# Group norm, shift and blur: twelve tiles held on chip, twelve loads before twelve stores, tables first on the load queue

**Profile.** The page is one execution under the profiler, slowest core; times in us unless marked ns, Lnnn a source line. Parts: engine busy times, 40 slices in busy tenths (PEclk is TensorE's granted clock), DMA queues, the critical chain, the costliest instruction groups (busy, mean ns, idle before and its releaser), DMA issues.

```text
span 155.8 us, 1007 instructions; the slowest of 8 cores (152.7 to 155.8 us)
## 1 busy us (share of the span) xinstructions
PE 49.0 (31%) x296; PEld 31.2 (20%) x296; DVE 118.8 (76%) x202; ACT 79.1 (51%) x68; POOL 0.2 (0%) x4
## 2 busy tenths in 40 slices
PE   0000000310031401499999336999404100000000
PEld 0000000210031401454443325555204100000000
DVE  2007899996999669999999999999997699980000
ACT  3001300008999999959999999679403343000000
POOL 0000000000000000000000000000000000000000
PEclk9999999999999999999999955699955555555555
DMA  4999999999999999999999989999999999999971
GB/s 114 261 270 338 338 337 337 360 341 320 349 366 324 353 337 349 349 341 400 391 257 223 328 278 435 362 353 351 353 349 374 345 341 349 345 337 339 358 271 55
DMA packets 3755, 50.54 MB, mean 324 GB/s; under 512 B 545, under 2 KB 674, under 8 KB 674
## 3 DMA queue, kind: packets, MB, share of 16 engines
q1 hardware_dynamic: 3456, 50.33, 95.1%
q10 hardware_dynamic: 290, 0.10, 0.3%
HBM read 25.27 MB, written 25.17 MB: 324 GB/s over the span
## 4 chain that ended last, share of the span: by engine, by line
DVE 67%; issue 11%; DMA 7%; ACT 4%; DVEq 0%; ACTq 0%
DVE tiles L671 18%; DVE pieces L573 14%; DVE tiles L667 12%; DVE work L652 8%; DMA work<-plan_row 7%; DVE work L646 7%; ACT work L444 3%; DVE mask L558 1%; DVE mean_var L580 1%; ACT shift L431 1%; DVE apart L603 1%; DVE scale L612 1%; DVE apart L600 1%; DVE var_i L605 0%; DVE nmean_g L598 0%
## 5 line engine op out<-in xcount | busy, mean ns | idle before, releaser
L418 ACT ACTIVATE unread<-tiles,nmean_i 128x4096 fp8e4<-128x4096 f32 x7 | 26.0, 3708 | 0.2
L671 DVE SCALAR_TENSOR_TENSOR tiles<-work,ratio,tiles 128x1568 f32<-128x1568 f32 (+13 forms) x20 | 25.1, 1254 | 0.5
L411 ACT ACTIVATE unread<-tiles 128x4096 fp8e4<-128x4096 f32 x7 | 25.2, 3606 | 0.2
L573 DVE BATCH_NORM_STATS2 pieces<-tiles 128x6 f32<-128x512 f32 x40 | 24.4, 677 | 0.0
L312 PE MATMUL nmean_ps<-nmean_i,mask 128*64 128x1 f32 x112 | 8.4, 222 | 48.7 <-DVE m_i L585 31.7
L312 PEld LDWEIGHTS nmean_ps<-nmean_i,mask 128*64 128x64 f32 x112 | 8.0, 180 | 49.5 <-DVE m_i L585 31.7
L444 ACT ACTIVATE work<-tiles,shift,scale 128x1536 f32<-128x1536 f32 (+7 forms) x12 | 17.5, 1456 | 0.4
L646 DVE SCALAR_TENSOR_TENSOR work<-work,ratio 128x1568 f32<-128x1568 f32 (+6 forms) x10 | 12.8, 1280 | 6.3 <-ACT work L444 5.9
L312 PE MATMUL var_ps<-var_i,mask 128*64 128x1 f32 x112 | 8.6, 244 | 27.3 <-DVE var_i L605 20.6
L424 ACT ACTIVATE std<-var_ps,tapsum_eps,tapsum 128x1 f32<-128x1 f32 x12 | 4.1, 341 | 23.9 <-PE var_ps L312 23.8
L312 PEld LDWEIGHTS var_ps<-var_i,mask 128*64 128x64 f32 x112 | 7.7, 210 | 28.8 <-DVE var_i L605 21.1
(11 more groups left out here) (40 smaller groups left out, 28.2 us busy)
## 6 DMA issues: line engine op xcount, KB each, us to landing
tiles<-x SPq DMA_DIRECT2D x12, 2048.0 KB, 36.6
out<-tiles SPq DMA_DIRECT2D x12, 2048.0 KB, 15.3
spare<-identity ACTq DMA_DIRECT2D x1, 64.0 KB, 17.6
table<-tables ACTq DMA_DIRECT2D x1, 36.0 KB
work<-plan_row ACTq DMA_DIRECT2D x1, 0.6 KB
```

Of the source, the lines that this page charges most:

```text
L411: nc.scalar.activation(unread[:], tiles[:, slot(t), :], ACT.Identity, scale=-1.0 / HW, accum_out=nmean_i[:, t:t + 1], saturate=False).then ...
L418: nc.scalar.activation(unread[:], tiles[:, slot(t), :], ACT.Square, bias=nmean_i[:, t:t + 1], accum_out=m2_i[:, t:t + 1], saturate=False). ...
L573: nc.vector.bn_stats(pieces[:, i, :], pieces_of(t)[:, i, :]).then_inc(pieces_done, 1)
L671: ins = nc.vector.scalar_tensor_tensor(y, b, ratio[:, (tap + 1) // 2, 2 * t + 1:2 * t + 2], y, ALU.mult, ALU.add)
```

**Timings so far.**

| | before |
|---|---|
| time, median of 3 runs | 157.33 us (157.14 to 157.71) |
| time of the profiled execution | 157.63 us |
| span of its slowest core (others 152.7 to 155.6) | 155.8 us |
| busy VectorE / ScalarE / TensorE | 118.8 / 79.1 / 49.0 us |
| bytes moved, mean rate | 50.54 MB, 324 GB/s |
| SyncE's queue (all loads of x and all stores), share of 16 DMA engines | 95.1% |
| ScalarE's queue (tables, plan row, identity) | 290 packets, 0.10 MB, 0.3% |
| load of x, issue to landing | 36.6 us median, 2 MB each |
| store, issue to landing | 15.3 us median, 2 MB each |

**Computes.**

```python
def _gn(v, G=32, eps=1e-5):                      # 12 channels a group
    g = v.reshape(B_, G, C_ // G, H_, W_)
    m, s = mean(g, axis=(2, 3, 4)), var(g, axis=(2, 3, 4))
    return ((g - m) / sqrt(s + eps)).reshape(v.shape)

def conv(inp, offset):
    off_round = round(offset)
    out = displace(inp, off_round)               # whole pixels, zeros from outside
    frac = offset - off_round
    dx, dy = field_x + frac[:, 0], field_y + frac[:, 1]
    kern = exp(-(dx * dx + dy * dy) / (2.0 * 0.5 ** 2))   # 3 x 3 a position
    kern = kern / sum(kern)
    return depthwise_conv(out, kern, padding=1)

return x + conv(_gn(x), L0_conv_offset)
```

**Patch.** All twelve tiles have a slot of their own. SyncE's queue takes the tables first, then twelve loads, then twelve stores; ScalarE's queue starts with the plan row. The room comes from smaller work buffers. The normalised image of tiles 2 and 5 is made in thirds, with two thirds kept at a time, and the row taps of these tiles go by thirds too; diagonals are kept for one of these tiles at a time. The normalised tile 1 lies in the slot of the twelfth tile, so the twelfth load waits for the row taps of tile 1, and its row taps go to PSUM. The general path is changed to fit.

```diff
-SLOTS = 11
+SCRATCH = 256
+SLOTS = 12
-BUFFER = {0: 0, 1: 1, 2: 0, 4: 1, 5: 0, 3: 2, 7: 1, 8: 2, 9: 1, 10: 2, 6: 0, 11: 1}
+NORMALISE_ORDER = [(0, 0), (1, 0), (2, 0), (2, 1), (4, 0), (2, 2), (5, 0), (5, 1), (3, 0), (7, 0), (8, 0), (5, 2),
+                   (9, 0), (10, 0), (6, 0), (11, 0)]
+BEFORE = {4: 0, 5: 2, 3: 4, 7: 4, 8: 3, 9: 5, 10: 5, 6: 5, 11: 8}
+THIRDS = 3
...
         def slot(t):
 
-            return t if t < SLOTS else slot(STORE_ORDER[t - SLOTS])
+            return t
...
         def normed_flat(t):
 
-            at = sum(NORMED[:BUFFER[t]])
-            return work[:, at:at + 1 + (H - SHIFT[t][0]) * PITCH[t]]
+            if t == 1:
+                return tiles_room[:, LAST_SLOT:LAST_SLOT + normed_size(t)]
+            return work[:, NORMED_AT[t]:NORMED_AT[t] + normed_size(t)]
...
         def rowblur(t):
-            if t in TENSOR_ROWS:
+            if t in TENSOR_ROWS or t == 1:
                 return rowblur_ps[:].rearrange("p n y x -> p (n y) x")
-            return by_rows(work, sum(NORMED), t)
+            return by_rows(work, BLURRED_AT, t)
...
             def load(t):
-                if t >= SLOTS:
-
-                    sp.wait_ge(stored[STORE_ORDER[t - SLOTS]], 16)
+                if t == TILES - 1:
+
+                    sp.wait_ge(last_slot_free, 1)
                 sp.dma_start(tiles[:, slot(t), :], x[t][:, 0:HW]).then_inc(loaded[t], 16)
...
-            for t in range(SLOTS):
+            sp.dma_start(table[:], tables).then_inc(table_in, 16)
+            for t in range(TILES):
                 load(t)
-            for t in STORE_ORDER[:2]:
-                store(t)
-            for t in range(SLOTS, TILES):
-                load(t)
-            for t in STORE_ORDER[2:]:
+            for t in STORE_ORDER:
                 store(t)
...
-                pe.wait_ge(diagonals_done, 2 * len(TENSOR_ROWS))
-                wait_normed(pe, t)
-                if n:
-
-                    wait_blurred(pe, TENSOR_ROWS[n - 1])
+                pe.wait_ge(diagonals_done, 2 * (n + 1))
+                wait_normed(pe, t, part)
+                wait_blurred(pe, TENSOR_ROWS[n - 1] if n else 1)
...
                 row_taps(2, 0)
                 row_taps(2, 1)
+                row_taps(2, 2)
...
                 row_taps(5, 0)
                 row_taps(5, 1)
+                row_taps(5, 2)
...
-            act.dma_start(table[:], tables).then_inc(table_in, 16)
             act.dma_start(row, plan_row).then_inc(table_in, 16)
             act.dma_start(diagonal[:, 0], identity).then_inc(diagonals_in, 16)
...
-                normalise(2)
+                normalise(2, 0)
+                normalise(2, 1)
                 root(4)
                 normalise(4)
                 mean_pass(7)
                 square_pass(7)
+                normalise(2, 2)
...
-                normalise(5)
+                normalise(5, 0)
+                normalise(5, 1)
...
                 root(8)
                 normalise(8)
+                normalise(5, 2)
...
+            def free_last_slot(t):
+
+                wait_rows(dve, t)
+                dve.sem_inc(last_slot_free, 1)
...
-                blur(1, {0: [(spread, 2)], 2: [(zero_edge, 4), (finish, 2)], 3: [(spread, 3)]})
+                blur(1, {0: [(spread, 2)], 1: [(free_last_slot, 1)], 2: [(finish, 2)], 3: [(spread, 3)]})
```

More of the change, by code:

```diff
@@ L111 @@
 assert NORM_ORDER == [t for r in range(len(ROUNDS)) for t in round_tiles(r)[1]] == EARLY_TILES + LAST_TILES
-assert NORM_ORDER[:TILES - SLOTS] == STORE_ORDER[:TILES - SLOTS]
+assert set(STORE_ORDER[:2]) == {0, 1} <= set(EARLY_TILES)
 def norm_shift_blur(nc, x, tables, plan_row, identity, out):
@@ L123, in norm_shift_blur, with normed_size, behind @@
     PITCH = [W - c + 1 for _, c in SHIFT]
-    NORMED = [1 + max((H - SHIFT[t][0]) * PITCH[t] for t in range(TILES) if BUFFER[t] == n)
-              for n in range(1 + max(BUFFER.values()))]
-    BLURRED = max((H - SHIFT[t][0]) * PITCH[t] for t in VECTOR_ROWS)
+    def normed_size(t):
+        rows = H - SHIFT[t][0]
+        return 1 + (2 * rows // THIRDS if t in TENSOR_ROWS else rows) * PITCH[t]
+    def behind(t):
+        return NORMED_AT[t] + normed_size(t) - 1
+    LAST_SLOT = (TILES - 1) * HW
+    NORMED_AT = {t: 0 for t in (0, 4, 3, 8, 11)}
+    NORMED_AT[7] = behind(3)
+    BLURRED_AT = max(normed_size(t) for t in (0, 4))
+    C_AT = BLURRED_AT + max(normed_size(t) - 1 for t in VECTOR_ROWS if t != 1)
+    NORMED_AT.update({t: C_AT for t in TENSOR_ROWS + [9]})
+    NORMED_AT[10] = behind(9)
+    NORMED_AT[6] = behind(10)
+    assert behind(7) < BLURRED_AT
     WIDE = W + 1
-    WORK = max(sum(NORMED) + BLURRED, 2 * (1 + H * WIDE))
+    WIDE_SIZE = 1 + H * WIDE
+    MOVES_AT = WIDE_SIZE
+    WORK = C_AT + max(normed_size(2), behind(6) + 1 - C_AT)
     BANK = 512
@@ L134, in norm_shift_blur @@
     MOVES_READY = 3 + 5 * BITS + 1
+    assert MOVES_AT + BITS * 3 * PAIRS <= WORK
     ctx = ExitStack()
@@ L142, in sem @@
             return ctx.enter_context(nc.semaphore(name))
-        tiles = sb("tiles", [P, SLOTS, HW])
+        tiles_room = sb("tiles", [P, LAST_SLOT + WIDE_SIZE])
         work = sb("work", [P, WORK])
@@ L167, in norm_shift_blur @@
         bit = sb("bit", [P, PAIRS])
-        spare = sb("spare", [P, max((1 + 2 * len(TENSOR_ROWS)) * P, BITS * 3 * PAIRS)])
+        diagonal = sb("diagonal", [P, 3, P])
         unread = sb("unread", [P, HW], f8)
@@ L196, in norm_shift_blur @@
         tensor_rows = sem("tensor_rows")
+        last_slot_free = sem("last_slot_free")
         col_taps = sem("col_taps")
@@ L199, in norm_shift_blur @@
         moved = sem("moved")
-        moves = spare[:, 0:BITS * 3 * PAIRS].rearrange("p (i m n) -> p i m n", i=BITS, m=3)
-        diagonal = spare[:, 0:(1 + 2 * len(TENSOR_ROWS)) * P].rearrange("p (n q) -> p n q", q=P)
+        wide_cleared = sem("wide_cleared")
+        tiles = tiles_room[:, 0:TILES * HW].rearrange("p (n e) -> p n e", e=HW)
+        moves = work[:, MOVES_AT:MOVES_AT + BITS * 3 * PAIRS].rearrange("p (i m n) -> p i m n", i=BITS, m=3)
         row = work[0:1, 0:6 * PAIRS].rearrange("p (k n) -> p k n", k=3)
@@ L230, in normed_flat, with wide_flat, wide @@
         def normed_flat(t):
-            at = sum(NORMED[:BUFFER[t]])
-            return work[:, at:at + 1 + (H - SHIFT[t][0]) * PITCH[t]]
+            if t == 1:
+                return tiles_room[:, LAST_SLOT:LAST_SLOT + normed_size(t)]
+            return work[:, NORMED_AT[t]:NORMED_AT[t] + normed_size(t)]
         def by_rows(flat, start, t):
-            return flat[:, start:start + (H - SHIFT[t][0]) * PITCH[t]].rearrange("p (y x) -> p y x", x=PITCH[t])
+            return flat[:, start:start + normed_size(t) - 1].rearrange("p (y x) -> p y x", x=PITCH[t])
         def rowblur(t):
-            if t in TENSOR_ROWS:
+            if t in TENSOR_ROWS or t == 1:
                 return rowblur_ps[:].rearrange("p n y x -> p (n y) x")
-            return by_rows(work, sum(NORMED), t)
-        def wide(a, start=1):
-            at = a * (1 + H * WIDE) + start
-            return work[:, at:at + H * WIDE].rearrange("p (y x) -> p y x", x=WIDE)
+            return by_rows(work, BLURRED_AT, t)
+        def wide_flat(t, a):
+            room, at = (work, 0) if a == 0 else (tiles_room, 0 if t in LAST_TILES else LAST_SLOT)
+            return room[:, at:at + WIDE_SIZE]
+        def wide(t, a, start=1):
+            return wide_flat(t, a)[:, start:start + H * WIDE].rearrange("p (y x) -> p y x", x=WIDE)
         def seen(t):
@@ L261, in parts, with normed_parts, wait_normed, wait_rows @@
             return 2 if t in TENSOR_ROWS else 1
+        def normed_parts(t):
+            return THIRDS if t in TENSOR_ROWS else 1
         def wait_blurred(engine, t):
             engine.wait_ge(blurred[t], parts(t))
-        def wait_normed(engine, t):
-            engine.wait_ge(normed_done, rank(t) + 1)
-        def wait_rows(engine, t, part=-1):
+        def wait_normed(engine, t, part=-1):
+            engine.wait_ge(normed_done, NORMALISE_ORDER.index((t, part % normed_parts(t))) + 1)
+        def wait_rows(engine, t, third=-1):
             if t in TENSOR_ROWS:
-                engine.wait_ge(tensor_rows, parts(t) * TENSOR_ROWS.index(t) + part % parts(t) + 1)
+                engine.wait_ge(tensor_rows, THIRDS * TENSOR_ROWS.index(t) + third % THIRDS + 1)
             else:
@@ L339, in row_taps @@
                 n = TENSOR_ROWS.index(t)
-                pe.wait_ge(diagonals_done, 2 * len(TENSOR_ROWS))
-                wait_normed(pe, t)
-                if n:
-                    wait_blurred(pe, TENSOR_ROWS[n - 1])
+                pe.wait_ge(diagonals_done, 2 * (n + 1))
+                wait_normed(pe, t, part)
+                wait_blurred(pe, TENSOR_ROWS[n - 1] if n else 1)
                 flat, cols = normed_flat(t), W - SHIFT[t][1]
[L347 to L350, removed]
+                rows = (H - SHIFT[t][0]) // THIRDS
+                for i in range(rows // BANK_ROWS):
```

(132 more changed lines are left out.)

**Effect.** Faster: a run takes 1.6% less time than it did.

| | before | after |
|---|---|---|
| time, median of 4 runs | 157.25 us (157.14 to 157.71) | 154.85 us (154.52 to 155.28) |
| profiled execution | 157.63 us | 155.28 us |
| span of the slowest core | 155.8 us | 153.5 us |
| bytes, mean rate | 50.54 MB, 324 GB/s | 50.54 MB, 329 GB/s |

The ratio is 0.9844, 95% interval 0.9812 to 0.9875: 1.6% faster, 2.4 us, a little more than the range of the prediction allows (its lower end was 154.9 us). In two later comparisons the kernel before took about 160 us on the chip in use, so kernels are compared there by their ratios to it.

The account below looks back on a forecast made before the run. The prediction took the kernel to be bound by transfers almost everywhere: 157.3 us less 1.1 us from the stretch at 70 to 98 us, with little at the start, gave 156.3 us, range 154.9 to 157.8 us.

Parts of the forecast that it names:

- The bound: Whole kernel: bound by transfers almost everywhere; both versions move 50.3 MB, so only stretches below the steady rate can give something.
- The middle term: From 70 to 98 us: one change from reads to writes instead of three, worth 1.1 us, most of it expected back.
- The tables first: At the start: x put back about 0.4 us, small packets no longer competing with x; sum put at zero.
- VectorE: its wait: VectorE's 10.45 us wait for the tables and the plan row should shrink by some 5 us.
- VectorE's early work does not set the end: VectorE does not set the kernel's end, since stores queue behind earlier ones; no time was counted for it.
- its stores would be ready sooner near 95 us: Near 95 us: VectorE's shorter wait makes stores ready a little sooner, which keeps the queue filled; no size given.
- the strongest slower case: First load late behind 128 small rows, as much lost at a single change; about 1 us added, 158.3 us; slower 0.13.

**Why the prediction had the direction right and the size too small.**

**Main cause.** The kernel is bound by transfers, and the gain is the load that no longer stands among stores. With only the twelfth load put back behind the stores of tiles 0 and 1, in a slot of its own and waiting for no landing, the kernel took 1.0042 of the kernel before (1.0013 to 1.0071); with all loads ahead of all stores it took 0.9844 (0.9812 to 0.9875) and 0.9897 (0.9827 to 0.9966) in two comparisons on two chips. A second load among stores made it 1.0154 (1.009 to 1.0217). With eleven slots, where the twelfth load does wait for a store to land, and with the tables first too, it was 1.0029 (0.9995 to 1.0064): the wait costs nothing on top. So the cause is the load's place, the turn from stores to a load and back, not the wait for a slot. What in the chip makes this turn slow is not shown.

**The bound: right.** The prediction said that only stretches below the steady rate could give something, since the bytes are the same, and named 70 to 98 us, where the twelfth load ran between stores. That is where the gain came. The other long stretches hardly moved (in the mean of the cores, 341 to 339 GB/s from 12 to 70 us and 349 to 348 GB/s from 98 to 148 us).

**The middle term: this is the step that failed.** The prediction priced the stretch from 70 to 98 us against the 345 GB/s on either side and got 1.1 us (157.3 - 1.1 is 156.2 us; it said 156.3, as most of the term was to come back). It counted three changes of direction there and took them all for a cost. But two of the three are passages from loads to stores, and these run above the steady rate (451 GB/s at the highest in both) and hide a part of what the turn to the load costs (147 GB/s at its lowest). The first of them stays after the change, so the rate to expect was not 345 GB/s: the stretch reached 363 GB/s over the cores, from 337, or 2.0 us. By the landings, the four transfers from behind the eleventh load to the store of tile 4 took 3.1 us less (26.4 to 23.2 us in the mean of the cores): this is the term that was put at 1.1 us. With the slots changed and the tables left where they were, the kernel took 156.61 us beside 159.62 and 157.29 beside 160.03, so this part alone is worth 3.0 and 2.7 us.

**The tables first, put at zero: they cost.** The prediction saw that the first load is put back by one issue, about 0.4 us, and held the smaller competition of small packets against it. On one chip the changed kernel took 157.62 us, and 156.61 us with the tables back on ScalarE's queue: 1.0 us lost, so the gain would have been larger still without them. With eleven slots the tables first came to 1.0029 (0.9995 to 1.0064). Where the 1.0 us arises is open: behind the tables the first packets of x took longer (2.2 us instead of 1.0 us on one core), but by the eleventh load only 0.2 us of delay was left in the mean of the cores.

**VectorE: its wait shrank by more than was said, and to no use.** The first work on the tables went from 12.31 to 3.17 us, 9.1 us where some 5 were forecast. Before the change the plan row of 0.6 KB was issued at 1.17 us on ScalarE's queue, behind the 128 rows of the table and beside the loads of x, and took 11.13 us. The table's packets took 0.03 us each, but they started over 8.7 us, from 3.05 to 11.73 us, and in that time 137 packets of x of 16 KB started, at 0.9 us each. The Trainium skill, "DMA: Bandwidth & Descriptors", "Queues, rings and completion order", says that each DMA engine takes turns between queues a whole packet at a time. By that rule small packets on the second queue wait for a large one at each turn, and the trace agrees with it: about one packet of x started for each of the table. In the changed kernel the plan row was issued at 0.73 us, ahead of the first load, with no table before it in its queue, and it and the table were in by 3.17 us. The prediction was right that VectorE's early work does not set the end: with the tables back on ScalarE's queue VectorE waited 10.5 us for the plan row again, and the kernel kept the whole gain (0.9798 of the kernel before). It was wrong that its stores would be ready sooner near 95 us. VectorE's 9.1 us went into 10.3 us of waits for loads that land no sooner. The last column tap of tile 2, which its store waits for, ended on the slowest core at 94.53 + 1.73 = 96.26 us, against 92.85 + 1.73 = 94.58 us before; in the mean of the cores that store was issued at 94.7 us, against 94.3 us before. After the change the queue even runs short there for a moment, the DMA share on the slowest core being 0.74 from 96 to 98 us. That small cost was not tried by itself.

**The forecast of the strongest slower case** (as much lost at a single change of direction as at three) did not come about: the single passage from loads to stores after the change shows no low (319 to 442 GB/s from 76 to 84 us on the slowest core).

**What to carry to other kernels.**

In a kernel bound by transfers, try all loads ahead of all stores where SBUF has the room: here one 2 MB load between stores cost 2.3 to 3.2 us of 160 us (1.0042 of the kernel before, against 0.9897 and 0.9844), whether or not it waited for anything. Judge a slow stretch by its parts of 2 us, since a high and a low within it can nearly cancel in the mean. Look at who waits after an engine that is given work earlier: here it only changed what it waited for, and the kernel was 1.0 us slower with the small transfer put first for it.

**What the runs showed of the hardware.**

Passing from loads to stores, a core moved 393 to 451 GB/s for 4 to 6 us, against 331 to 349 GB/s of loads or stores alone. Passing from stores to a load it fell to between 147 and 254 GB/s, for 6 us in the kernel before and for 8 us with the twelfth load in its own slot, at a busy share of the DMA engines of 0.90 to 1.01 in the mean; packets of 16 KB that took 0.6 us in the high took 1.4 us in the low. The Trainium skill, "DMA: Bandwidth & Descriptors", "Two DMAs through the same engine are not ordered", says that an engine's descriptors are pipelined and that its read and write sides are separate queues; the high rate fits reads and writes in flight together, but no run here separates this from an effect of the memory, and the reason for the low stays open.

A busy DMA engine is not a fast one: with the tables' 288-byte rows first on the load queue, the 16 engines of one core had a share of 0.65 in the first 4 us and moved 79 GB/s. The rows themselves made up 0.06 of that share; the first sixteen packets of x behind them took 2.2 us each, against 1.0 us with the tables on the other queue.
